# Key and value biases inside once-recentred weights, and reciprocal roots from ScalarE with a Newton step

**Profiler page.** How to read it: one execution, slowest core, us unless ns; L and a number is a source line. 1 busy time by engine, 2 the same in 40 slices (tenths; PEclk the granted TensorE clock), 3 DMA queues, 4 the chain that set the end, 5 groups by cost and what they waited for, 6 DMA issues and landing times.

```text
span 634.8 us, 11820 instructions
## 1 busy us (share of the span) xinstructions
PE 610.9 (96%) x3285; PEld 514.8 (81%) x3285; DVE 561.3 (88%) x1160; ACT 467.2 (74%) x858; POOL 530.9 (84%) x616
## 2 busy tenths in 40 slices
PE   6999999999987999999999999998989999999997
PEld 4888998989976777787787778787768988898996
DVE  6899999998868999999999999998989878787773
ACT  5677676777576888888888888887557767777662
POOL 1599889897747999999999999998847998888863
PEclk8999999999998999999999999998999999999999
DMA  7740000000000000000000000000001021010221
GB/s 242 255 135 1 1 2 0 0 0 2 2 0 1 1 2 1 1 2 0 0 0 0 0 0 0 0 0 2 0 2 35 33 67 68 33 66 33 67 68 66
DMA packets 19284, 18.79 MB, mean 30 GB/s; under 512 B 1328, under 2 KB 19248, under 8 KB 19248
## 3 DMA queue, kind: packets, MB, share of 16 engines
q1 hardware_dynamic: 19248, 18.36, 8.9%
HBM read 9.97 MB, written 8.39 MB: 29 GB/s over the span
## 4 chain that ended last, share of the span: by engine, by line
POOL 25%; PE 24%; issue 18%; DVE 2%; ACT 1%; POOLq 0%; DVEq 0%
PE bank L1309 12%; PE bank L1357 8%; POOL rhalf L295 7%; POOL ret L302 6%; POOL kact L284 5%; POOL bhalf L277 4%; PE bank L1330 2%; POOL bhalf L275 1%; POOL rhalf L293 1%; PE bank L1493 1%; POOL xk_lo L309 0%; DVE diff L415 0%; ACT xn L837 0%; ACT normed L1005 0%; PE bank L1482 0%
## 5 line engine op out<-in xcount | busy, mean ns | idle before, releaser
L1437 PE MATMUL bank<-wkv,m_xnT 128*128 128x256 f32 x480 | 117.1, 387 | 4.6 <-ACT m_xnT L966 4.6
L1357 PE MATMUL bank<-wffn,kact 128*128 128x256 f32 x512 | 116.3, 380 | 1.4 <-DVE kact L433 1.4
L1437 PEld LDWEIGHTS bank<-wkv,m_xnT 128*128 128x128 f32 x480 | 89.5, 191 | 26.4 <-ACT m_xnT L966 10.8
L1357 PEld LDWEIGHTS bank<-wffn,kact 128*128 128x128 f32 x512 | 95.0, 190 | 13.8 <-DVE kact L433 1.9
L309 POOL TENSOR_TENSOR xk_lo<-xk,xk_hi 128x1024 fp32r<-128x1024 f32 x30 | 71.1, 2370 | 40.1 <-ACT xk_hi L853 40.1
L1173 POOL TENSOR_TENSOR res<-res,gating_buffers 128x1024 f32 (+1 forms) x31 | 74.7, 2411 | 13.7 <-DVE gating_buffers L440 13.5
L654 DVE TENSOR_TENSOR xn<-bank,khat 128x1024 f32<-128x1024 f32 x64 | 77.7, 1215 | 1.3
L654 DVE TENSOR_TENSOR gating_buffers<-bank,khat 128x1024 f32<-128x1024 f32 x64 | 77.3, 1209 | 1.4 <-PE bank L1466 1.4
L1166 POOL TENSOR_TENSOR xr_lo<-xr,xr_hi 128x1024 fp32r<-128x1024 f32 x30 | 71.1, 2371 | 1.3
L1493 PE MATMUL bank<-wo_centred,normedT 128*128 128x256 f32 x256 | 67.0, 391 | 4.8 <-DVE res L693 2.2
L1309 PE MATMUL bank<-wffn_hi,xr_hi 128*128 128x256 f32 x240 | 67.5, 281 | 0.0
(11 more groups left out here) (144 smaller groups left out, 1603.6 us busy)
## 6 DMA issues: line engine op xcount, KB each, us to landing
res<-x SPq DMA_DIRECT2D x15, 512.0 KB, 4.3
out<-res SPq DMA_DIRECT2D x15, 512.0 KB, 2.9
res<-x SPq DMA_DIRECT2D x2, 256.0 KB, 3.3
out<-res SPq DMA_DIRECT2D x2, 256.0 KB, 2.1
wffn<-w_k SPq DMA_DIRECT2D x1, 256.0 KB, 4.5
wffn<-w_r SPq DMA_DIRECT2D x1, 256.0 KB, 5.7
wo<-w_o SPq DMA_DIRECT2D x1, 256.0 KB, 5.9
wffn<-w_v SPq DMA_DIRECT2D x1, 256.0 KB, 6.2
```

What stands on the lines that cost most here:

```text
L1357: last = nc.tensor.matmul(dst[:, i, :], x[:, f, i * P:(i + 1) * P], wffn[:, w, f, :], start=f == 0, stop=f == FC - 1)
L1437: last = nc.tensor.matmul(dst[:, i, :], m_xnT[:, f, i * P:(i + 1) * P], wkv[:, f, col:col + D], start=False, stop=f == FC - 1, skip_group_ ...
```

**Starting point.**

- time: 635.78 us (635.77 to 635.79)
- span of the profiled execution: 634.8 us
- TensorE, matmuls busy: 610.9 us (96%)
- VectorE busy: 561.3 us (88%)
- GpSimd busy: 530.9 us (84%)
- ScalarE busy: 467.2 us (74%)
- chain that ended last: GpSimd 25%, TensorE 24%, issue 18%
- RECIPROCAL n_rstd (L624), 128x2, in the memory stage: 19 in 160 us, 153 ns of one

**Reference program.**

```python
x = x + 0.5 * ffn(layernorm(x)); x = x + attn(layernorm(x)); x = x + 0.5 * ffn(layernorm(x))

# attn, the part that the change touches
keys = (x @ Wk.T + bk).reshape(B, L, N_QUAT, 4)
knorm = jnp.linalg.norm(keys, axis=-1, keepdims=True)
keys = keys / jnp.maximum(knorm, NORM_EPS)
values = (x @ Wv.T + bv).reshape(B, L, N_QUAT, 4)
bound = quat_mul(values, keys)
memory = jnp.cumsum(bound, axis=1)
retrieved = quat_mul(memory, quat_conj(keys)).reshape(B, L, D) / jnp.sqrt(positions)[None, :, None]
mu = jnp.mean(retrieved, axis=-1, keepdims=True)
var = jnp.var(retrieved, axis=-1, keepdims=True)
normed = (retrieved - mu) / jnp.sqrt(var + LN_EPS) * ln_g + ln_b
return x + (normed @ Wo.T + bo)
```

**Patch.** Once, in the first stage, the key and value weights are recentred: the column means over the 256 input rows are taken off, and a 256th of the bias is put on every row, by two fp32 matmuls of 512 columns, one bf16 matmul and two subtractions on VectorE. The normalized rows that are projected get one added to each element. The projections then start their PSUM sums themselves, and the two bias copies of a step, the bias matmuls of the first projections and the kept bias are gone. The roots of the memory stage (and of the second feed-forward stage's first statistics) are taken as reciprocal square roots on ScalarE, with a Square for half of their square beside it; VectorE does one Newton step, `check = v * half`, `inverse = (1.5 - check) * root`, each a scalar_tensor_tensor, in place of RECIPROCAL. The table loaded ahead of the memory stage is that of Abs_reciprocal_sqrt. The core of the diff:

```diff
+            def centre_kv_weights():
+
+                dve.wait_ge(kv_averaged, 1)
+                for f in range(FC):
+                    nc.vector.tensor_tensor(wkv[:, f, :], wkv[:, f, :], v_flat[:, 2 * D:4 * D], ALU.subtract).then_inc(kv_centred, 1)
+
+            def corrected(dst, check, root):
+
+                return nc.vector.scalar_tensor_tensor(dst, check, 1.5, root, ALU.subtract, ALU.mult, reverse0=True)
...
+                            if stage == 0:
+                                centre_kv_weights()
...
                 def ln_inverse(j, b):
-                    dve.wait_ge(m["std_done"], 2 * j + b + 1)
-                    nc.vector.reciprocal(n_rstd[:, b, :], n_std[:, b, :]).then_inc(m["rstd_done"], 1)
+                    s = 2 * j + b
+                    dve.wait_ge(m["n_half_done"], s + 1)
+                    for i in range(2):
+                        last = nc.vector.scalar_tensor_tensor(n_check[:, b, i:i + 1], n_mv[:, b, i, 1:2], eps_pos[:, bass.ds(j * 2 + i, 1)],
+                                                              n_half[:, b, i:i + 1], ALU.add, ALU.mult)
+                    last.then_inc(m["n_check_done"], 1)
+                    dve.wait_ge(m["n_check_done"], s + 1)
+                    corrected(n_rstd[:, b, :], n_check[:, b, :], n_root[:, b, :]).then_inc(m["rstd_done"], 1)
...
                 def key_inverse(j, b):
                     s = 2 * j + b
-                    dve.wait_ge(m["knorm_done"], s + 1)
+                    dve.wait_ge(m["k_half_done"], s + 1)
+                    nc.vector.scalar_tensor_tensor(k_check[:, :, :], above[:, :, :], NORM_EPS ** 2, k_half[:, :, :],
+                                                   ALU.add, ALU.mult).then_inc(m["k_check_done"], 1)
+                    dve.wait_ge(m["k_check_done"], s + 1)
                     need(dve, m["khat_done"], s)
-                    nc.vector.reciprocal(kinv[:, :, :], knorm[:, :, :]).then_inc(m["kinv_done"], 1)
+                    corrected(kinv[:, :, :], k_check[:, :, :], k_root[:, :, :]).then_inc(m["kinv_done"], 1)
...
+                def roots(j, b):
+                    s = 2 * j + b
+                    act.wait_ge(m["mv_done"], s + 1)
                     for i in range(2):
-                        last = nc.scalar.activation(n_std[:, b, i:i + 1], n_mv[:, b, i, 1:2], ACT.Sqrt,
+                        last = nc.scalar.activation(n_root[:, b, i:i + 1], n_mv[:, b, i, 1:2], ACT.Abs_reciprocal_sqrt,
                                                     bias=eps_pos[:, bass.ds(j * 2 + i, 1)])
-                    last.then_inc(m["std_done"], 1)
+                    last.then_inc(m["n_root_done"], 1)
+                    act.wait_ge(m["n_root_done"], s + 1)
+                    nc.scalar.activation(n_half[:, b, :], n_root[:, b, :], ACT.Square, scale=ROOT_HALF).then_inc(m["n_half_done"], 1)
...
-                def keep_bias():
-                    act.wait_ge(kv_bias_summed, 1)
-                    nc.scalar.copy(kv_bias[:, :], bank[3][:, 1, :]).then_inc(kv_bias_kept, 1)
-                    act.wait_ge(kv_bias_kept, 1)
-
-                def bias_keys(j, b):
-
-                    s = 2 * j + b
-                    act.wait_ge(m["khat_done"], s)
-                    nc.scalar.copy(keys, kv_bias[:, 0:D].unsqueeze(1).to_broadcast([P, 2, D])).then_inc(m["K_bias_done"], 1)
-
-                def bias_values(j, b):
-                    s = 2 * j + b
-                    act.wait_ge(bprod_done[1], s - 1)
-                    nc.scalar.copy(values[b], kv_bias[:, D:].unsqueeze(1).to_broadcast([P, 2, D])).then_inc(m["V_bias_done"], 1)
...
-                def key_norm(j, b):
+                def key_root(j, b):
                     s = 2 * j + b
 
                     act.wait_ge(m["ksum_done"], s + 1)
+                    need(act, m["k_check_done"], s)
                     nc.scalar.activation(above[:, :, :], ksum[:, :, :], ACT.Relu, bias=minus_least[:, :]).then_inc(m["above_done"], 1)
                     act.wait_ge(m["above_done"], s + 1)
                     need(act, m["kinv_done"], s)
-                    nc.scalar.activation(knorm[:, :, :], above[:, :, :], ACT.Sqrt, bias=least[:, :]).then_inc(m["knorm_done"], 1)
+                    nc.scalar.activation(k_root[:, :, :], above[:, :, :], ACT.Abs_reciprocal_sqrt,
+                                         bias=least[:, :]).then_inc(m["k_root_done"], 1)
+                    act.wait_ge(m["k_root_done"], s + 1)
+                    nc.scalar.activation(k_half[:, :, :], k_root[:, :, :], ACT.Square, scale=ROOT_HALF).then_inc(m["k_half_done"], 1)
...
                         if not has(b, 1):
                             next_evict()
                         if ahead:
-                            bias_keys(j + 1, b)
                             evict_xT(j + 1, b)
                         if behind:
                             evict_nT(j - 1, b)
                         if has(b, 1) and not has(b, 2):
                             next_normalize()
                         if ahead:
-                            bias_values(j + 1, b)
                             add_normalized(j + 1, b)
                             key_square(j + 1, b)
                         if has(b, -1):
-                            std(*at(j, b, -1))
+                            roots(*at(j, b, -1))
                         if ahead:
-                            key_norm(j + 1, b)
+                            key_root(j + 1, b)
...
+            def average_kv_weights():
+
+                pe.wait_ge(wkv_in, 16 * 4)
+                pe.wait_ge(bias_rows_ready, 2)
+                pe.wait_ge(ffn_sems[0]["gated_done"], 1)
+                for f in range(FC):
+                    nc.tensor.matmul(v_flat[:, 2 * D:4 * D], mean_of[:, :], wkv[:, f, :], start=f == 0, stop=False)
+                nc.tensor.matmul(v_flat[:, 2 * D:4 * D], minus_share[:, :], bias3[:, 0:2 * D], start=False, stop=True).then_inc(kv_averaged, 1)
...
-                def value(j, b):
+                def value(j, b, between=lambda: None):
 
                     s = 2 * j + b
                     pe.wait_ge(e["kact_done"], 2 * s + 2)
                     need(pe, e["gated_done"], s)
                     by_token(v_tok, kact, 2, 0, CT // 2).then_inc(e["v_done"], 1)
+                    between()
                     by_token(v_tok, kact, 2, CT // 2, CT).then_inc(e["v_done"], 1)
...
+                        if stage == 0 and has(b, -1) and not has(b, -2):
+                            average_kv_weights()
+                            value(j, b, lambda: pe.wait_ge(kv_centred, FC))
+                        else:
+                            value(j, b)
...
-                                                    start=False, stop=f == FC - 1, skip_group_check=True)
+                                                    start=i == 0 and f == 0, stop=f == FC - 1, skip_group_check=True)
                     last.then_inc(done, 1)
 
-                def project_and_bias(dst, col, done):
-
-                    for i in range(2):
-                        for f in range(FC):
-                            nc.tensor.matmul(dst[:, i, :], m_xnT[:, f, i * P:(i + 1) * P], wkv[:, f, col:col + D],
-                                             start=i == 0 and f == 0, stop=False, skip_group_check=True)
-                        last = nc.tensor.matmul(dst[:, i, :], ones[:, :], bias3[:, col:col + D], start=False, stop=True,
-                                                skip_group_check=True)
-                    last.then_inc(done, 1)
-
                 def project_keys(j, b):
                     s = 2 * j + b
                     pe.wait_ge(m["xnT_done"], s + 1)
-                    pe.wait_ge(m["K_bias_done"], s - 1)
+                    pe.wait_ge(m["khat_done"], s)
                     project(keys, 0, m["K_done"])
 
                 def project_values(j, b):
                     s = 2 * j + b
-                    pe.wait_ge(m["V_bias_done"], s - 1)
+                    pe.wait_ge(bprod_done[1], s - 1)
                     project(values[b], D, m["V_done"])
...
```

More of the change, by code:

```diff
@@ L27 @@
 NORM_EPS = 1e-12
+ROOT_HALF = 0.5 ** 0.5
 STAT = 6
@@ L118, in macaron @@
         bias3 = sb("bias3", [P, 3 * D], BF16)
-        kv_bias = sb("kv_bias", [P, 2 * D])
         ones = sb("ones", [P, P], BF16)
+        minus_share = sb("minus_share", [P, P], BF16)
         ident = sb("ident", [P, P])
@@ L141, in macaron @@
         f_std = sb("f_std", [P, 2, CT])
+        f_half = sb("f_half", [P, 2, CT])
+        f_check = sb("f_check", [P, 2, CT])
         minus_mean = sb("minus_mean", [P, 2, CT])
@@ L164, in macaron @@
         x_var = sb("x_var", [P, B, NT])
-        x_std = sb("x_std", [P, B, NT])
+        x_root = sb("x_root", [P, B, NT])
+        x_half = sb("x_half", [P, B, NT])
+        x_check = sb("x_check", [P, B, NT])
         x_rstd = sb("x_rstd", [P, B, NT])
         x_shift = sb("x_shift", [P, B, NT])
+        x_shift_up = sb("x_shift_up", [P, B, NT])
```

(102 more changed lines are left out.)

**Effect.** Slower: a run takes 9.5% more time than it did.

| | before | after |
|---|---|---|
| time, median | 635.77 us (635.25 to 635.79) | 695.87 us (695.59 to 696.13) |
| span of the profiled execution | 634.8 us | 694.4 us |
| TensorE, matmuls busy | 610.9 us (96%) | 627.7 us (90%) |
| VectorE busy | 561.3 us (88%) | 620.1 us (89%) |
| GpSimd busy | 530.9 us (84%) | 532.2 us (77%) |

The ratio is 1.0949, with a 95% interval of 1.0935 to 1.0962. Of the 59.6 us by which the span grew, 55.4 lie between the first and the last khat, that is, in the memory loop, and another 3.8 behind the last khat, where the norms of the last steps are still to come. VectorE's busy time grew by 58.8 us, though what it computes in the loop hardly grew.

The account below looks back on a forecast made before the run. VectorE, held by waits for GpSimd, was to set the memory loop's step: keys plus 0.55 us, norms plus 1.25, cut to plus 1.25 a step, some 40 us over 32 steps. It predicted 674 us, range 650 to 696 us.

Parts of the forecast that it names:

- the new instructions would wait for GpSimd: Memory loop, VectorE: small instructions reading two SBUF tensors wait for GpSimd's running 0.73 us instruction, the first about 0.37 us.
- The norms: Memory loop, row norms' Newton step on VectorE: 0.37 + 0.73 + about 0.3 = 1.4 us for 0.15, plus 1.25 us.
- The keys: Memory loop, keys' Newton step on VectorE: 0.37 + 0.73 + twice 0.2 = 1.5 us for 0.94, plus 0.55 us.
- The discount: Memory loop: VectorE sets the step, GpSimd idles more, waits shorten by about a quarter, leaving plus 1.25 us a step.
- the two bias copies that go: Memory loop, ScalarE: two copies of 0.59 us each mostly sit beside its wait for khat; their removal gains nothing.
- Centring the weights: Early step: centring wkv holds the value matmuls for about 2 us.
- the bias matmuls: Between the stages: the bias matmuls and the copy that go give back 1 to 2 us.
- The way to faster: Memory loop: small instructions slip in between GpSimd's at 0.2 us each, step falls 0.2 us: 630 us; chance of faster 0.09.

**Why the prediction was right about the cause and short on its size.**

The main cause of the 60.1 us is this: the Newton step reads two tensors in SBUF with each of its five small VectorE instructions a step, such an instruction waits until the GpSimd instruction in progress ends, and in the memory loop one is nearly always in progress (before the change GpSimd was busy for 97.6 of the 100 us from 300 to 400 us). With one of the two tensors of each moved to PSUM (for all but the keys of the first two steps), and the same instructions in the same order on VectorE, the kernel took 641.48 us instead of 695.87: 54.4 of the 60.1 us go with this wait. The bias part alone took 635.25 us beside 634.91 for the kernel before, and the roots alone 694.25.

- That the new instructions would wait for GpSimd was right. It had been read from two small instructions of the kernel before that ended within 0.03 us of a GpSimd instruction's end; after the change they end 0.02 us behind one. The Trainium skill, page "SBUF — State Buffer", section "SBUF: two separate sides", says that VectorE's second pair of ports is shared with GpSimd under an exclusive lock, which a VectorE operation with two SBUF inputs needs against a GpSimd operation that reads SBUF, and that the loser "fully blocks". These traces agree with that: 0.65 us for two elements per partition with both tensors in SBUF, 0.156 us with one in PSUM, and 0.16 us with both in SBUF once GpSimd has stopped.
- The norms were mis-sized. The prediction gave them 0.37 us of wait for the first instruction, 0.73 for the dependent one and 0.3 for the rest, 1.4 us for 0.15: plus 1.25 us a step. In this it let the second n_check slip through together with the first. The trace shows that it does not: the pair lasts 1.30 us and reaches over the ends of two GpSimd instructions, and n_rstd waits for a third. The chain took 1.91 us from its first instruction to the product behind it. In the kernel before the n_rstd RECIPROCAL started 0.08 us ahead of that product, so the norms cost 1.83 us more a step.
- The keys were mis-sized the other way: plus 0.55 us forecast, and measured 1.16 us from k_check to khat (326.80 to 327.96) against 0.98 to 1.06 with RECIPROCAL, plus 0.1 to 0.2. At that place GpSimd had run dry, 1.23 us of idling for the product just made, so that k_check found nobody to wait for. With the norms' operands alone in PSUM, GpSimd idled less and k_check lasted 545 ns instead of 276.
- The discount failed, and this is the step of the prediction that put 674 us in place of 696. The prediction took a quarter off all waits, because GpSimd would idle more, and came from 1.80 to 1.25 us a step. GpSimd did idle more, but in two pieces a step, ahead of the instructions that take VectorE's products; the norms' chain stands where GpSimd works back to back and paid in full. From the first khat to the last a step grew by 1.79 us (10.40 less 8.61), and in the middle of the loop by 1.91 (10.44 less 8.53, 14 steps each), which is about what the two chains gained (1.83, and 0.1 to 0.2). Without the discount the forecast would have been some 693 us. That its 1.80 us lie so near is luck: it is the sum of a term that was 0.6 us too low and one that was 0.4 us too high. The forecast's own terms, moreover, add up to 676 or 677 us, not to 674. The range ended at 696, level with the measured time.
- Nothing for the two bias copies that go: right. With these alone gone, ScalarE's busy time fell from 467.2 to 434.9 us and the kernel's time stayed within 0.25%.
- Centring the weights was to hold an early step for 2 us, and the bias matmuls to give 1 to 2 back: right as a sum, since the bias part alone left the time as it was. The second half of the value matmuls waited 0.22 us for the centred weights, behind 1.9 us of averaging matmuls, and GpSimd's first instruction of the memory loop started at 185.9 us instead of 185.6. What the bias matmuls gave back was not measured by itself.
- The way to faster, in which the small instructions slip in between GpSimd's, did not come about with both tensors in SBUF. With one in PSUM they no longer waited, and a middle step then took 8.57 us against 8.53: even so the Newton step gains nothing here, since the 0.3 us that it saves on the keys is used up by the norms.

**What to carry to other kernels.**

Where GpSimd works without a break, count for each small VectorE instruction how many of its tensors lie in SBUF: with two, the scalar_tensor_tensor instructions here lasted until the GpSimd instruction in progress ended, even at one element per partition. Several such instructions in a row paid once each, also when they did not depend on each other (the pair of n_check, 1.30 us), and the place in the step decided as much as the number: next to a stretch where GpSimd was idle, k_check took its bare 276 ns. A few floats per partition in a corner of a PSUM bank that is idle at the time were enough to avoid the norms' wait and took the kernel from 695.87 to 662.01 us.

**What the runs showed of the hardware.**

A VectorE instruction with one input tensor in SBUF can be held too: the TENSOR_SCALAR in fp32 from SBUF to SBUF. In the kernel before L605 takes 140 ns at its shortest, where GpSimd is idle (175.12 us), and 765 at its longest, both for 8 elements. Its longest, and GpSimd's instruction beside it, in the timeline:

```profile
207.46 0.77 DVE L605 TENSOR_SCALAR x_gain<-x_rstd 128x8 f32<-128x8 f32 x1
...
207.47 0.73 POOL L293 TENSOR_TENSOR rhalf<-gating_buffers 128x256 f32<-128x256 f32 x1
```

It ended at 208.23 us and GpSimd's at 208.20. It is not held each time: at 186.96 us, just as a GpSimd instruction ended (186.97), it took 0.17 us for 48 elements. The RECIPROCAL of the key norms shows no such thing: 922 to 953 ns over all 32 of them before the change, the first with GpSimd idle (181.1 us) and most of the others next to a busy one. GpSimd in turn loses little by the waits: L294, which was issued while kinv held on, has a mean of 754 ns after the change (31 instructions, 300 to 460 us) and 746 ns before it (38 instructions of L284, 260 to 420 us). That GpSimd fell behind came from VectorE's lateness, not from slower instructions of its own.
